# Part of the band in the image's own step, strided convolution ahead of attend, seven convolution units in the tail

## Chip, core and metric

One core of a Trainium2 chip runs the whole batch. The metric is the device time of one execution in microseconds, median over runs. All data are float32.

## What is computed

Input x is 8 images of 32 channels, 128 x 128. Two blocks are added to it in turn.

```python
x = x + L0(_gn(x))      # _gn: 32 groups of one channel: (v - mean) / sqrt(var + 1e-5)
x = x + L1(_gn(x))

def L0(x):              # attention over channels
    phi1 = softmax(conv1x1(x, w_phi) over the whole image).reshape(b, c, n)
    g1   = softmax(conv1x1(x, w_g) over the whole image).reshape(b, c, n)
    att  = einsum('bcn,bdn->bcd', g1, phi1)
    y    = einsum('bcd,bdn->bcn', att, conv1x1(x, w_theta).reshape(b, c, n))
    return conv1x1(y, w_mask)

def L1(x):              # a 3x3 kernel of its own for every image
    q, k = split(conv(x, w_qk, stride 3))          # each l2-normalised per image
    attn = correlations of padded q with k at 5 x 5 shifts
    ak   = conv(attn, weight);  ak = ak / norm(ak)
    kern = weight + ak * temperature
    return relu(conv(x, kern, padding 1))
```

## The kernel before

The kernel is written by hand, engine by engine, with semaphores; each engine runs its own program in order. `run_steps` calls ten steps. Step t works on three images at once: attention of image t, the kernel of image k = t-1, the convolution of image c = t-2. Step 0 has no kernel and no convolution (`kern`, `conv` False), step 1 no convolution, steps 8 and 9 no attention (`first` False); `ahead` tells that a next image's statistics are made.

An image lies in SBUF as 128 partitions: half of the rows (h), parity, channel. `x1` (three buffers) holds x after the first block. `band` (two slots by h) holds the normalised image with the neighbouring rows that a 3x3 convolution needs: of each half's 128 partitions 64 are its own rows, written by ScalarE's `normalise_band` (L1026), and 64 are halo rows that SP copies by DMA (`halos`, L327) from own rows. A band has 32 pairs of rows; a chunk of the convolution reads 4 pairs.

TensorE's program (`step`, L574) mixes in the convolution of image c: `conv_units` (L428) yields 24 units, 8 chunks of 3 columns of the kernel; a unit is two matmuls of 512 columns, which the trace shows as four. `fill(n)` issues the next n units wherever it stands, so units cover waits. A chunk starts when VectorE has emptied its bank (`finish(n)`, which adds the chunk to x1). Where a step has no convolution, `idle(n)` issues filler matmuls (L625) instead.

The order on TensorE in a steady step: logits in two groups (L490), the maximum over the image, units, `attend` (L541, waits for ScalarE's exponentials), `strided_conv` for q and k in two runs (L504) with the softmax denominator between, y1 (L665), the next image's mean, `turn` (transposes of q and k, L514), z (L675), `turn` of the halo rows of q, the norm of q and k (L688), four apply rounds (L557) whose results ScalarE writes to x1 (L1117), `correlate` (L524) and `correlate_last` (L530), `correlate_weight` (L460), `kernel_norms` (L468), the mean for the second group norm (L448), `place_kernel` (L476). From the correlations on, the kernel goes from engine to engine: ScalarE copies the sums (L1126) and squares (L1039), VectorE clamps the norm (L798), GpSimd takes the inverse root (L1143), VectorE makes `kern_sb` (L808), TensorE transposes it, VectorE and ScalarE copy it into `conv_w` (L817, L1044). Beside it run the statistics of x1 (L905), mean and variance (L762 to L766) and `neg_mr` (L1011), which `normalise_band` needs. This stretch, from the correlations to the next step's first units, is called the tail.

SP's program (`step`, L379) is one queue in order: the halos, four stores of the convolved image, the halo rows of q, the shifted copies of k, the load of image t+2. A wait holds all that stands behind it.

Of the kernel before, what the change touches and what calls it, by code (L numbers as in the profile page):

```python
# [28 lines left out]
ACT = mybir.ActivationFunctionType  # L29
AX = mybir.AxisListType  # L30

B, C, H, W = 8, 32, 128, 128
# [41 lines left out]
SHIFT_CUT = 112  # L74

# [13 lines left out]
def build(nc, x, consts, weights, out):  # L89
# [4 lines left out]
    with ExitStack() as ctx:  # L94
# [179 lines left out]
        def per(b, n, k):  # L274

            return b * n + k
# [34 lines left out]
        def _(sp):  # L311
# [15 lines left out]
            def halos(t, slot, order):  # L327


                b0, b1 = band[slot]  # L330
                g = PAIRS - 1
                copies = (
                    ((b0[64:96, 1:PAIRS], b0[32:64, 0:g]), (b0[96:128, 0:g], b0[0:32, 1:PAIRS]),
                     (b1[0:32, 0:1], b0[32:64, g:PAIRS])),
                    ((b1[0:32, 1:PAIRS], b1[96:128, 0:g]), (b1[32:64, 0:g], b1[64:96, 1:PAIRS]),
                     (b0[96:128, g:PAIRS], b1[64:96, 0:1])),
                )
                for h in order:
                    sp.wait_ge(band_own[h], per(t, 1, 1))
                    for dst, src in copies[h]:  # L340
                        sp.dma_start(dst, src).then_inc(band_halo, 16)
# [37 lines left out]
            def step(t, slot, conv=True, kern=True, first=True, ahead=True):  # L379
                k, c = t - 1, t - 2  # L380
                if kern and first:
                    halos(k, 1 - slot, (0, 1))
                elif kern:
                    sp.wait_ge(band_own[0], per(k, 1, 1))
                    sp.dma_start(band[1 - slot][0][96:128, 0:PAIRS - 1], band[1 - slot][0][0:32, 1:PAIRS]
                                 ).then_inc(band_halo, 16)
                if conv:
                    store(c, 0)
                if kern:
                    q_halos(k)  # L390
                if kern and first:
                    shift_k(k)
                if conv:
                    store(c, 1)
                if t + 2 < B:
                    sp.wait_ge(apply_bank, per(t, CHUNKS, CHUNKS))
                    load(t + 2, slot)
                if conv:
                    store(c, 2)
                    store(c, 3)  # L400
                if not (first or kern):
                    for s in range(3):
                        for n in range(STORES):
                            sp.wait_ge(stored[s][n], 64 * ((B - s + 2) // 3))
# [5 lines left out]
        def _(pe):  # L410
            def await_band(b):

                if b < B - 1:
                    pe.wait_ge(band_halo, per(b, 96, 96))
                else:
                    pe.wait_ge(band_halo, per(b, 96, 16))
                    for h in range(HALVES):
                        pe.wait_ge(band_own[h], per(b, 1, 1))
                        pe.wait_ge(band_copied[h], 1)
# [154 lines left out]
            def step(t, slot, conv=True, kern=True, first=True, ahead=True):  # L574
# [70 lines left out]
                fill(8)  # L645
                idle(7)
                if first:
                    attend(t)
                if kern:
                    if first:  # L650
                        pe.wait_ge(logit_out, per(t, CHUNKS, CHUNKS))
                    strided_conv(k, 1 - slot, (0,))
                if first:
                    pe.wait_ge(part_done, per(t, 1, 1))
                    nc.tensor.matmul(ps_den, const("ones"), part2[:], start=True, stop=True
                                     ).then_inc(den_done, 1)
                if kern:
                    strided_conv(k, 1 - slot, (1,))
                if not kern:
                    pe.wait_ge(weights_in, 16)  # L660
                    idle(1)
                if first:

                    pe.wait_ge(att_out, per(t, 1, 1))
                    nc.tensor.matmul(ps_y1, att_sb[:], weight("mask"), start=True, stop=True  # L665
                                     ).then_inc(y1_done, 1)
                if ahead:
                    column_mean(0, x_own, t + 1, x_mean)
                fill(2)
                if kern:  # L670
                    pe.wait_ge(qk_out, per(k, 2, 2))
                    turn(k, (0, 1), range(QB))
# [5 lines left out]
                fill(1)  # L678
                if kern:
                    pe.wait_ge(q_halo, per(k, 32, 32))  # L680
                    pe.wait_ge(q_dup, per(k, 2, 2))
                    turn(k, (2,), (-2, -1, QB, QB + 1))
                    fill(1)

                    if ahead:
                        pe.wait_ge(x_vareps, per(t + 1, 1, 1))
                    pe.wait_ge(qk_sq2, per(k, 1, 1))
                    nc.tensor.matmul(ps_nrm, const("ones"), sq2[:], start=True, stop=True  # L688
                                     ).then_inc(nrm_done, 1)
                    pe.wait_ge(turned_out, per(k, 2, 2))  # L690
                    if first:
                        pe.wait_ge(apply_ready, per(t, 1, 1))
                next(applied, None)
                next(applied, None)
# [9 lines left out]
                next(applied, None)  # L704
                if kern:
                    correlate_last()
                next(applied, None)
                if not first:
                    fill(1)
                if kern:  # L710
                    idle(1)
                    correlate_weight(k)
                    fill(1)
                    kernel_norms(k)
                    fill(1)
                if not kern:
# [15 lines left out]
        def _(dve):  # L732
# [111 lines left out]
            def step(t, slot, conv=True, kern=True, first=True, ahead=True):  # L844
# [86 lines left out]
                turn_logits(0)  # L931
# [4 lines left out]
                finish(1)  # L936
# [8 lines left out]
                if ahead:  # L945
                    dve.wait_ge(x_loaded[1 - slot], slot_loads(t + 1, 1 - slot))
                    x_stats_bn(1 - slot, range(0, 2))
                finish(4)
                if ahead:
                    x_stats_bn(1 - slot, range(2, 3))  # L950
# [27 lines left out]
                finish(5)  # L978
# [22 lines left out]
                finish(6)  # L1001
                if kern:
                    kernel_norm(k)
                    make_kernel(k)
                if first:
                    moments(1, t, y_link, y_mean, mean[1], y_vareps)
                if kern:
                    spread_kernel(k, 1 - slot)
                if first:
                    dve.wait_ge(y_rstd, per(t, 1, 1))  # L1010
                    V.scalar_tensor_tensor(neg_mr[:], mean[1][:], -1.0, rstd[1][:], ALU.mult, ALU.mult  # L1011
                                           ).then_inc(y_neg, 1)
                finish(7)
# [5 lines left out]
        def _(act):  # L1019
# [6 lines left out]
            def normalise_band(b, slot, halves):  # L1026

                act.wait_ge(x1_out, per(b, CHUNKS, CHUNKS))
                act.wait_ge(y_neg, per(b, 1, 1))
                if b >= 2:  # L1030
                    act.wait_ge(conv_bank, per(b - 2, CHUNKS, CHUNKS))
                for h in halves:
                    own_rows = slice(64 * h, 64 * h + 64)
                    A.activation(band[slot][h][own_rows, :, 1:1 + W], x1[b % 3][own_rows], ACT.Identity,  # L1034
                                 bias=neg_mr[own_rows], scale=rstd[1][own_rows]).then_inc(band_own[h], 1)
# [50 lines left out]
            def step(t, slot, conv=True, kern=True, first=True, ahead=True):  # L1086
                k, c = t - 1, t - 2
                if kern:
                    normalise_band(k, 1 - slot, (0, 1) if first else (0,))
# [32 lines left out]
                take_x1(2)  # L1122
                if kern:
# [14 lines left out]
        def _(pool):  # L1138
# [12 lines left out]
            def step(t, slot, conv=True, kern=True, first=True, ahead=True):  # L1151
                if ahead:
                    inverse_root(rstd[0][:], vareps[0][:], x_vareps, t + 1, x_rstd)
                if kern:
                    inverse_root(inv_nrm[:], nrm[:], nrm_max, t - 1, nrm_inv)
                    inverse_root(kinv[:], knrm[:], knrm_max, t - 1, knrm_inv)
                if first:
                    inverse_root(rstd[1][:], vareps[1][:], y_vareps, t, y_rstd)

# [76 lines left out]
```

## Time and profile before

| | us |
|---|---|
| median of 3 runs (lowest, highest) | 498.46 (497.98, 501.07) |
| the profiled execution, its own time | 496.74 |
| its span, first to last instruction | 494.9 |

| engine | busy us | share of the span |
|---|---|---|
| TensorE, matmul | 449.1 | 91% |
| VectorE | 294.3 | 59% |
| ScalarE | 205.3 | 41% |
| GpSimd | 25.1 | 5% |

All rows below are of the profiled execution, and times in it count from its first instruction. The clock that TensorE was granted is given as a share of 2.4 GHz (0.5 is 1.2 GHz).

### The profile page before, as it was taken

To read this page: it belongs to the slowest core of one execution; us is meant where nothing else is said; L and a number is where in the kernel's file an instruction comes from. 1 tells how busy PE (TensorE), PEld (TensorE's weight loads), DVE (VectorE), ACT (ScalarE), POOL (GpSimd) and SP (SyncE) were. 2 spreads that over 40 slices of the span, in tenths; PEclk is the share of its full clock that TensorE was granted. 3 is DMA by queue.
4 is the path that set the end of the run, shared out by engine and by line. 5 is a ranking of instruction groups with operands and counts; after the bars stand their busy time and mean duration, and the time that the engine had idled before them with its cause. 6 is when DMAs were issued, how large, how long until landed. Compare 5 with 4: busy or idle time off the path is not lost.

```text
span 494.9 us, 8369 instructions
## 1 busy us (share of the span) xinstructions
PE 449.1 (91%) x3388; PEld 188.1 (38%) x3388; DVE 294.3 (59%) x713; ACT 205.3 (41%) x403; POOL 25.1 (5%) x37
## 2 busy tenths in 40 slices
PE   5896998999988999799989999899889997789995
PEld 2352343624352334334352335243533443235431
DVE  6788774389347946686638844892578045823321
ACT  1043745364445625472527443644356153512100
POOL 1000001000010001000100010000100000000000
PEclk9999997999998999999998999999989998879998
DMA  8902932656187806791497329760529050502154
GB/s 238 197 0 60 216 67 76 127 107 151 39 191 166 192 4 170 171 201 45 111 221 170 87 64 210 163 152 27 137 57 199 3 153 7 119 9 44 44 110 102
DMA packets 51858, 56.98 MB, mean 115 GB/s; under 512 B 5686, under 2 KB 42444, under 8 KB 50892
## 3 DMA queue, kind: packets, MB, share of 16 engines
q1 hardware_dynamic: 51820, 56.45, 50.7%
q8 instruction: 26, 0.43, 0.4%
q14 instruction: 12, 0.10, 0.1%
HBM read 17.95 MB, written 16.78 MB: 70 GB/s over the span
## 4 chain that ended last, share of the span: by engine, by line
PE 76%; DVE 13%; ACT 7%; issue 2%; POOL 1%; ACTq 0%; POOLq 0%
PE conv_ps L438 33%; PE wide L504 12%; PE mats L524 6%; PE conv_ps L625 5%; ACT x L1117 4%; PE wide L557 4%; PE wide L490 3%; DVE bn L905 3%; PE mats L541 3%; PE wide L514 2%; PE mats L530 2%; DVE band L870 2%; PE conv_ps L453 2%; DVE kern_sb L808 1%; DVE conv_w L817 1%
## 5 line engine op out<-in xcount | busy, mean ns | idle before, releaser
L438 PE MATMUL conv_ps<-band,conv_w 128*64 128x512 f32 x768 | 187.8, 622 | 2.3 <-DVE conv_w L817 1.1
L438 PEld LDWEIGHTS conv_ps<-band,conv_w 128*64 128x64 f32 x768 | 50.6, 140 | 99.7 <-issue 82.9
L750 DVE SCALAR_TENSOR_TENSOR x<-conv_ps,x 128x512 f32<-128x512 f32 x64 | 43.7, 683 | 45.4 <-PE conv_ps L438 45.0
L905 DVE BATCH_NORM_STATS2 bn<-x 128x6 f32<-128x512 f32 x64 | 40.2, 682 | 50.5 <-ACT x L1117 50.3
L504 PE MATMUL wide<-band,weight_sb 128*64 128x462 f32 (+1 forms) x192 | 61.0, 780 | 3.8 <-DVE band L870 3.8
L1101 ACT ACTIVATE raw<-raw,neg_max 128x512 f32<-128x512 f32 x64 | 45.5, 711 | 43.9 <-DVE neg_max L939 38.6
L1034 ACT ACTIVATE band<-x,neg_mr,rstd 64x4096 f32<-64x4096 f32 x15 | 57.1, 3805 | 8.2 <-DVE neg_mr L1011 5.5
L1117 ACT ACTIVATE x<-wide,mean_x 128x512 f32<-128x512 f32 x64 | 39.7, 688 | 26.1 <-PE wide L557 25.2
L857 DVE TENSOR_SCALAR_CACHE_REDUCE raw<-wide 128x512 f32<-128x512 f32 x64 | 40.3, 686 | 6.5 <-PE wide L490 6.4
L1056 ACT COPY qk<-wide 128x168 f32<-128x168 f32 (+1 forms) x48 | 10.5, 291 | 77.6 <-PE wide L504 77.6
L776 DVE BATCH_NORM_STATS2 bn<-xin 128x6 f32<-128x512 f32 x64 | 39.6, 676 | 2.6 <-DMA xin<-x 2.6
L924 DVE STREAM_TRANSPOSE raw<-raw 128x1024 f32<-128x1024 f32 x32 | 39.5, 1234 | 0.1
L557 PE MATMUL wide<-xin,apply_w 64*32 64x512 f32 x512 | 34.5, 627 | 5.2 <-ACT x L1117 4.2
L625 PE MATMUL conv_ps<-const_sb 128*128 128x512 f32 x74 | 35.4, 612 | 0.0
L524 PEld LDWEIGHTS mats<-kT,qT 128*128 128x128 f32 x224 | 30.6, 190 | 5.7 <-issue 5.7
L524 PE MATMUL mats<-kT,qT 128*128 128x160 f32 x224 | 32.5, 303 | 0.0
L504 PEld LDWEIGHTS wide<-band,weight_sb 128*64 128x64 f32 x192 | 13.8, 149 | 34.2 <-issue 34.1
L793 DVE TENSOR_SCALAR xin<-xin,mean_x,rstd 128x1024 f32<-128x1024 f32 x32 | 24.8, 809 | 0.3
L490 PE MATMUL wide<-xin,weight_sb 32*32 32x512 f32 x512 | 21.5, 603 | 1.6 <-DVE xin L793 1.6
L1126 ACT ACTIVATE corr_sb<-mats,qk_scale 128x160 f32<-128x160 f32 x8 | 3.2, 394 | 47.4 <-PE mats L530 47.4
L1044 ACT COPY conv_w<-mats 32x96 f32<-32x96 f32 (+1 forms) x32 | 7.1, 269 | 34.5 <-PE mats L476 34.4
L1143 POOL TENSOR_TENSOR rstd<-vareps,half_power 128x1 f32<-128x1 f32 x16 | 8.8, 548 | 225.9 <-DVE vareps L766 225.9
(103 smaller groups left out, 361.9 us busy)
## 6 DMA issues: line engine op xcount, KB each, us to landing
out<-x SPq DMA_DIRECT2D x128, 128.0 KB, 2.5
band<-band SPq DMA_DIRECT2D x29, 503.8 KB, 6.2
xin<-x SPq DMA_DIRECT2D x28, 512.0 KB, 9.1
kT<-kT SPq DMA_DIRECT2D x14, 196.0 KB
kT<-kT_ends SPq DMA_DIRECT2D x14, 196.0 KB
xin<-x SPq DMA_DIRECT2D x8, 192.0 KB, 4.2
weight_sb<-weights SPq DMA_DIRECT2D x1, 816.5 KB, 8.3
xin<-x SPq DMA_DIRECT2D x4, 128.0 KB, 5.0
```

Of the source, the lines that this page charges most:

```text
L438: mm = nc.tensor.matmul(conv_ps[64 * h:64 * h + 64, c % CONV_BANKS, :], conv_w[slot][:, h, kw, :], band[slot][h][:, PPC * c:PPC * (c + 1), ...
L504: mm = nc.tensor.matmul(wide[64 * h:64 * h + 64, u, 0:n * Q2], w_qk[:, 2 * h + u, kw, :], band[slot][h][:, g0:g0 + 3 * (n - 1) + 1:3, 1 + ...
L524: nc.tensor.matmul(ps_corr, qT[:, h, hl:hl + 4, :], kT[:, :, h, hl, :], start=(n == 0), stop=(n == len(CORR_STEPS) - 1))
L557: mm = nc.tensor.matmul(wide[p0:p0 + C, 2 * (m % 2) + s, :], apply_w[64 * s:64 * s + 64, C * h:C * (h + 1)], rows[64 * s:64 * s + 64, 2 * ...
L625: nc.tensor.matmul(conv_ps[:, 0, :], ident, const_sb[:, 0:BANK], start=True, stop=True)
L750: V.scalar_tensor_tensor(y, conv_ps[:, c % CONV_BANKS, :].rearrange("p (g w) -> p g w", w=W), 0.0, y, ALU.max, ALU.add).then_inc(y_out, 1)
L776: ins = V.bn_stats(bn[0][:, c, :], xin[slot][:, c, :])
L857: V.tensor_scalar(raw[:, 1 + n // 2, BANK * (n % 2):BANK * (n % 2) + BANK], wide[:, n % 4, :], 0.0, None, ALU.add, ALU.max, accum_out=mx[: ...
L905: ins = V.bn_stats(bn[1][:, n, :], x1[t % 3][:, PPC * n:PPC * (n + 1), :])
L1034: A.activation(band[slot][h][own_rows, :, 1:1 + W], x1[b % 3][own_rows], ACT.Identity, bias=neg_mr[own_rows], scale=rstd[1][own_rows]).the ...
L1101: A.activation(logits[:, n, i], logits[:, n, i], ACT.Exp, bias=neg_max[:, i:i + 1], accum_out=part[:, i, n:n + 1]).then_inc(exp_done, 1)
L1117: A.activation(pairs[:, m, s], wide[:, n % 4, :].rearrange("p (a x) -> p a x", a=2), ACT.Identity, bias=mean_x[slot][:]).then_inc(x1_out, 1)
```

## The change

Each band is normalised in two parts. Part 0, pairs 0 to 15, is written at the end of the image's own step, the half h = 0 ahead of ScalarE's `spread_kernel` and h = 1 behind it; it waits until the convolution that still reads the slot has done five chunks. Part 1, pairs 16 to 31, is written at the head of the next step. The halo copies are cut likewise, ten per image instead of six. The last image's band stays whole.

On TensorE the strided convolution moves ahead of attend, the transposes move up, the mean for the second norm moves ahead of `kernel_norms`, and the units are dealt out anew: 5 instead of 8 ahead of the strided convolution, single units in the middle, 7 from the correlations on. On ScalarE the last x1 pieces move ahead of the correlation copies. On VectorE chunks are finished in other places and y's mean and `neg_mr` come ahead of the kernel. On GpSimd y's root comes ahead of the kernel's. On SP store 1 moves ahead of the copies for q and k.

The core of the diff:

```diff
 # SP: step
                 if kern and first:
-                    halos(k, 1 - slot, (0, 1))
+                    halos(k, 1 - slot, ((1, 0), (1, 1)))
...
                 if conv:
                     store(c, 0)
+                    store(c, 1)
                 if kern:
                     q_halos(k)
                 if kern and first:
                     shift_k(k)
-                if conv:
-                    store(c, 1)
...
                 if conv:
                     store(c, 2)
+                if ahead:
+                    halos(t, slot, ((0, 0),))
+                if conv:
                     store(c, 3)
+                if ahead:
+                    halos(t, slot, ((0, 1),))
 # TensorE: step
-                fill(8)
+                fill(5)
                 idle(7)
-                if first:
-                    attend(t)
                 if kern:
                     if first:
                         pe.wait_ge(logit_out, per(t, CHUNKS, CHUNKS))
-                    strided_conv(k, 1 - slot, (0,))
-                if first:
+                    strided_conv(k, 1 - slot)
+                if first:
+                    attend(t)
                     pe.wait_ge(part_done, per(t, 1, 1))
...
                 if kern:
-                    strided_conv(k, 1 - slot, (1,))
+                    pe.wait_ge(qk_out, per(k, 2, 2))
+                    turn(k, (0, 1), range(QB))
...
+                fill(1)
                 if first:
                     pe.wait_ge(att_out, per(t, 1, 1))
...
                 if ahead:
                     column_mean(0, x_own, t + 1, x_mean)
-                fill(2)
-                if kern:
-                    pe.wait_ge(qk_out, per(k, 2, 2))
-                    turn(k, (0, 1), range(QB))
+                if kern:
+                    pe.wait_ge(q_halo, per(k, 32, 32))
+                    pe.wait_ge(q_dup, per(k, 2, 2))
+                    turn(k, (2,), (-2, -1, QB, QB + 1))
+                fill(1)
...
                 if kern:
-                    idle(3)
-                if kern and first:
-                    next(applied, None)
-                    next(applied, None)
                     fill(1)
+                next(applied, None)
+                next(applied, None)
+                if kern:
+                    idle(2)
                 if kern:
                     pe.wait_ge(k_shifted, per(k, 128, 128))
                     correlate()
...
                     correlate_last()
...
+                fill(1)
+                if kern:
+                    correlate_weight(k)
+                if not kern:
+                    idle(3)
+                if first:
+                    column_mean(1, y_own, t, y_mean)
+                fill(1)
                 if kern:
                     idle(1)
-                    correlate_weight(k)
-                    fill(1)
+                    if first:
+                        pe.wait_ge(y_vareps, per(t, 1, 1))
                     kernel_norms(k)
-                    fill(1)
+                    fill(3)
                     idle(2)
-                if first:
-                    if kern:
-                        pe.wait_ge(knrm_max, per(k, 1, 1))
-                    column_mean(1, y_own, t, y_mean)
-                fill(2)
-                idle(1)
-                if kern:
                     place_kernel(k)
                 fill(CHUNKS * K)
 # ScalarE: step
                 if kern:
-                    normalise_band(k, 1 - slot, (0, 1) if first else (0,))
+                    normalise_band(k, 1 - slot, ((1, 0), (1, 1)) if first else ((2, 0),))
...
                 take_x1(2)
+                take_x1(3)
                 if kern:
                     act.wait_ge(qk_scaled, per(k, 1, 1))
...
-                take_x1(3)
                 if kern:
                     square_kernel(k)
+                if ahead:
+                    normalise_band(t, slot, ((0, 0),))
+                if kern:
                     spread_kernel(k, 1 - slot)
+                if ahead:
+                    normalise_band(t, slot, ((0, 1),))
```

## Rows read from the trace of the kernel before

**Rows 1.** Page: busy us, share, instructions by engine; the chain by engine.
```profile
PE 449.1 (91%) x3388; PEld 188.1 (38%) x3388; DVE 294.3 (59%) x713; ACT 205.3 (41%) x403; POOL 25.1 (5%) x37
...
PE 76%; DVE 13%; ACT 7%; issue 2%; POOL 1%; ACTq 0%; POOLq 0%
```

**Rows 2.** Windows, two steady steps: length, busy by engine, granted clock, DMA share, GB/s.
```profile
207.80:260.10 52.30, 49.13 (x412) 20.71 (x411) 34.25 (x87) 25.45 (x50) 3.04 (x4) 1.00 0.62 139
260.10:313.50 53.40, 50.19 (x413) 20.88 (x411) 34.36 (x87) 25.45 (x50) 3.04 (x4) 0.97 0.60 136
```

**Rows 3.** Chain that ended last: start, length, what; heads of steps 2 to 8.
```profile
103.02 2.80 PE conv_ps L438 x12
...
154.76 4.21 PE conv_ps L438 x12
...
210.67 1.69 PE wide L490 x32
...
264.62 1.07 PE wide L490 x32
...
365.85 4.49 PE conv_ps L438 x12
...
419.03 5.25 PE conv_ps L438 x12
```

**Rows 4.** Timeline, TensorE, step 4: start, length, line, count, idle before.
```profile
217.40 7.09 PE L438 MATMUL conv_ps<-band,conv_w 128*64 128x512 f32 x32
224.31 2.03 PE L541 MATMUL mats<-raw 128*64 128x64 f32 x64
226.18 3.89 PE L504 MATMUL wide<-band,weight_sb 128*64 128x462 f32 x12
...
236.13 0.99 PE L514 MATMUL wide<-const_sb,qk 128*128 128x128 f32 x7
...
239.87 1.08 PE L438 MATMUL conv_ps<-band,conv_w 128*64 128x512 f32 x4
...
243.75 2.25 PE L557 MATMUL wide<-xin,apply_w 64*32 64x512 f32 x32 [0.61 <-ACT x L1117]
...
253.06 0.41 PE L460 MATMUL mats<-corr_sb,weight_sb 128*96 128x96 f32 x2 [0.84 <-ACT corr_last_sb L1127]
...
256.86 0.39 PE L448 MATMUL cols<-own,const_sb 128*128 128x6 f32 x2 [0.26 <-DVE knrm L798]
258.57 0.47 PE L476 MATMUL mats<-const_sb,kern_sb 96*128 96x96 f32 x3 [1.32 <-DVE kern_sb L808]
```

**Rows 5.** Timeline, VectorE, step 4.
```profile
237.72 0.68 DVE L750 SCALAR_TENSOR_TENSOR x<-conv_ps,x 128x512 f32<-128x512 f32 x1
240.15 0.23 DVE L982 TENSOR_SCALAR sq<-const_sb,sq 128x2 f32<-128x2 f32 x1 [1.75 <-ACT raw L1076]
...
254.20 1.28 DVE L905 BATCH_NORM_STATS2 bn<-x 128x6 f32<-128x512 f32 x2 [6.62 <-ACT x L1117]
...
256.66 0.14 DVE L798 TENSOR_SCALAR knrm<-cols 96x1 f32<-96x1 f32 x1
```

**Rows 6.** Timeline, ScalarE, head of step 4.
```profile
208.10 7.64 ACT L1034 ACTIVATE band<-x,neg_mr,rstd 64x4096 f32<-64x4096 f32 x2 [0.42 <-issue]
```

**Rows 7.** Timeline, SP's queue, step 4: issues of the halo copies.
```profile
211.94 7.97 SPq L341 DMA_DIRECT2D band<-band  x6
```

**Rows 8.** Halo copies, line L341, one step: issue ns and landing, least, median, most.
```profile
L341 SPq DMA_DIRECT2D band<-band x6: 547/1110/1835, 211.9 to 218.1; - x6
...
DMA to landing us min/median/max: 4.2/5.9/6.3
```

**Rows 9.** Chain that ended last, step 1: apply rounds and fillers.
```profile
81.95 3.59 PE wide L557 x32
85.54 3.04 PE conv_ps L625 x6
88.58 1.88 PE wide L557 x32
```

More of the change, by code:

```diff
@@ L74 @@
 SHIFT_CUT = 112
+BAND_CUT = 16
 def columns(table):
@@ L330, in halos @@
                 b0, b1 = band[slot]
[L331 to L340, printed above, removed]
+                g, m = PAIRS - 1, BAND_CUT
+                copies = {
+                    (0, 0): ((b0[64:96, 1:m + 1], b0[32:64, 0:m]), (b0[96:128, 0:m - 1], b0[0:32, 1:m])),
+                    (0, 1): ((b1[0:32, 1:m + 1], b1[96:128, 0:m]), (b1[32:64, 0:m - 1], b1[64:96, 1:m]),
+                             (b0[96:128, g:PAIRS], b1[64:96, 0:1])),
+                    (1, 0): ((b0[64:96, m + 1:PAIRS], b0[32:64, m:g]), (b0[96:128, m - 1:g], b0[0:32, m:PAIRS]),
+                             (b1[0:32, 0:1], b0[32:64, g:PAIRS])),
+                    (1, 1): ((b1[0:32, m + 1:PAIRS], b1[96:128, m:g]), (b1[32:64, m - 1:g], b1[64:96, m:PAIRS])),
+                }
+                for part, h in order:
+                    sp.wait_ge(band_own[h], per(t, 2, part + 1))
+                    for dst, src in copies[part, h]:
                         sp.dma_start(dst, src).then_inc(band_halo, 16)
@@ L381, in step @@
                 if kern and first:
-                    halos(k, 1 - slot, (0, 1))
+                    halos(k, 1 - slot, ((1, 0), (1, 1)))
                 elif kern:
-                    sp.wait_ge(band_own[0], per(k, 1, 1))
+                    sp.wait_ge(band_own[0], per(k, 2, 1))
                     sp.dma_start(band[1 - slot][0][96:128, 0:PAIRS - 1], band[1 - slot][0][0:32, 1:PAIRS]
@@ L413, in await_band @@
                 if b < B - 1:
-                    pe.wait_ge(band_halo, per(b, 96, 96))
+                    pe.wait_ge(band_halo, per(b, 160, 160))
                 else:
-                    pe.wait_ge(band_halo, per(b, 96, 16))
+                    pe.wait_ge(band_halo, per(b, 160, 16))
                     for h in range(HALVES):
-                        pe.wait_ge(band_own[h], per(b, 1, 1))
+                        pe.wait_ge(band_own[h], per(b, 2, 1))
                         pe.wait_ge(band_copied[h], 1)
@@ L677, in step @@
                 fill(1)
-                fill(1)
                 if kern:
-                    pe.wait_ge(q_halo, per(k, 32, 32))
-                    pe.wait_ge(q_dup, per(k, 2, 2))
-                    turn(k, (2,), (-2, -1, QB, QB + 1))
-                    fill(1)
                     if ahead:
@@ L703, in step @@
                     correlate()
-                next(applied, None)
+                    correlate_last()
+                fill(1)
                 if kern:
[L706 to L709, printed above, removed]
+                    correlate_weight(k)
[4 more added lines that the diff above has]
+                fill(1)
                 if kern:
                     idle(1)
-                    correlate_weight(k)
-                    fill(1)
+                    if first:
+                        pe.wait_ge(y_vareps, per(t, 1, 1))
                     kernel_norms(k)
-                    fill(1)
-                if not kern:
+                    fill(3)
                     idle(2)
-                if first:
-                    if kern:
-                        pe.wait_ge(knrm_max, per(k, 1, 1))
-                    column_mean(1, y_own, t, y_mean)
-                fill(2)
-                idle(1)
-                if kern:
                     place_kernel(k)
@@ L930, in step @@
                     V.tensor_reduce(mx2[:], mx[:], AX.X, ALU.max).then_inc(max_own, 1)
-                turn_logits(0)
+                finish(1)
                 if first:
@@ L935, in step @@
                                     ).then_inc(max_across, 1)
-                finish(1)
+                turn_logits(0)
                 if first:
@@ L946, in step @@
                     dve.wait_ge(x_loaded[1 - slot], slot_loads(t + 1, 1 - slot))
[L947 to L950, printed above, removed]
+                    x_stats_bn(1 - slot, range(0, 3))
                 if first:
@@ L977, in step @@
                                            ).then_inc(apply_ready, 1)
-                finish(5)
+                finish(4)
                 if kern:
@@ L1000, in step @@
                     own_stats(1, y_link, y_own)
-                finish(6)
-                if kern:
-                    kernel_norm(k)
-                    make_kernel(k)
+                finish(5)
                 if first:
@@ L1007, in step @@
                 if kern:
-                    spread_kernel(k, 1 - slot)
+                    kernel_norm(k)
                 if first:
@@ L1012, in step @@
                                            ).then_inc(y_neg, 1)
+                if kern:
+                    make_kernel(k)
+                finish(6)
+                if kern:
+                    spread_kernel(k, 1 - slot)
                 finish(7)
@@ L1024, in setup, with normalise_band @@
                 A.activation(warm[:], half_power[:], ACT.Exp)
-            def normalise_band(b, slot, halves):
+            def normalise_band(b, slot, pieces):
                 act.wait_ge(x1_out, per(b, CHUNKS, CHUNKS))
                 act.wait_ge(y_neg, per(b, 1, 1))
-                if b >= 2:
-                    act.wait_ge(conv_bank, per(b - 2, CHUNKS, CHUNKS))
-                for h in halves:
+                for part, h in pieces:
+                    g0, g1, read = ((0, BAND_CUT, BAND_CUT // PPC + 1), (BAND_CUT, PAIRS, CHUNKS),
+                                    (0, PAIRS, CHUNKS))[part]
+                    if b >= 2:
+                        act.wait_ge(conv_bank, per(b - 2, CHUNKS, read))
                     own_rows = slice(64 * h, 64 * h + 64)
-                    A.activation(band[slot][h][own_rows, :, 1:1 + W], x1[b % 3][own_rows], ACT.Identity,
+                    A.activation(band[slot][h][own_rows, g0:g1, 1:1 + W], x1[b % 3][own_rows, g0:g1], ACT.Identity,
                                  bias=neg_mr[own_rows], scale=rstd[1][own_rows]).then_inc(band_own[h], 1)
@@ L1155, in step @@
                     inverse_root(inv_nrm[:], nrm[:], nrm_max, t - 1, nrm_inv)
-                    inverse_root(kinv[:], knrm[:], knrm_max, t - 1, knrm_inv)
                 if first:
                     inverse_root(rstd[1][:], vareps[1][:], y_vareps, t, y_rstd)
+                if kern:
+                    inverse_root(kinv[:], knrm[:], knrm_max, t - 1, knrm_inv)
             run_steps(setup, step)
```

## Prediction

> **What bounds the kernel now.** I read the busy shares first, then the chain that ended last, then the windows by step, and last the timelines of one step. TensorE is busy 91% of the span, and the chain runs on it for 76%; the rest of the chain is 13% VectorE and 7% ScalarE, in short pieces [rows 1]. A steady step holds the work of three images (attention of t, kernel of t-1, convolution of t-2) and takes 52.3 us, of which TensorE is busy 49.1 [rows 2]. So it is bound by TensorE plus the gaps in which TensorE waits for a chain on other engines. The first convolution of step 2 starts at 103.02 and that of step 8 at 419.03: six steps in 316.0 us, 52.7 each [rows 3].
>
> The gaps lie in two places. In the tail of a step (correlations, kernel norm, kernel, next logits) TensorE waits 0.84 for the copies of the correlation sums, 0.26 for the norm and 1.32 for the finished kernel, and in the apply rounds 0.61 for ScalarE [rows 4]: 3.03 a step, 18.2 in six. Behind the tail comes a second loss. At the head of three of the six steps the three convolution units take 4.21 to 4.49 instead of 2.80 [rows 3], and the step that begins so is granted a mean clock of 0.97 where its neighbour has 1.00 [rows 2]: after a tail of gaps and short matmuls the clock has fallen to 1.2 GHz. That is about 1.55 each, 4.65 in all. The steps with full clock lose something else: the second group of logits takes 1.69 instead of 1.07, because VectorE, late from the tail, has not emptied the banks [rows 3]; 0.62, twice, 1.24.
>
> **The change part by part.**
>
> Units kept for the tail. Of the 24 units of a convolution the old order has two left after the correlations, the new one seven: one over the copies, one over y's mean and variance, three over the kernel, two after the placing. A unit is 7.09/8 = 0.89 us in a row and 1.08 alone [rows 4]. The first 1.08 exceeds the 0.84 of the copies. From the norm's clamp on VectorE (256.66) to the placing (258.57) the kernel chain takes 1.91 [rows 4, 5]; three units are 2.86, so 0.9 is to spare. The two units after the placing (1.97) cover the spreading into conv_w, with the next logits behind them. If that cover failed, the 1.32 would come back. The new wait of TensorE, for y's variance ahead of the norm, holds everything behind it; it can be met because y's statistics no longer wait 6.62 for the last x1 pieces, which used to stand behind the correlation copies on ScalarE [rows 5] and now stand ahead of them. On GpSimd y's root now stands ahead of the kernel's; y's variance comes a unit ahead of the norm matmul, so it should be over when the kernel's is asked for. I book the four gaps as gone: 0.61 too, since a unit between the apply rounds gives ScalarE time. 18.2 us; with the gaps the fallen clock and late logits: 5.9.
>
> Strided convolution ahead of attend. Same instructions in another order: nothing by itself. Attend then runs up to 5.1 later than now (two strided runs of at most 3.89, less three units of 0.89), so the exponentials, done when it starts at 224.31 now [rows 4], are no wait. What the strided runs covered, the chain from denominator to att_sb, is now covered by the transposes (0.99) and one unit (1.08). What is late next is the norm of q and k: TensorE reaches it after three single units where it had five; VectorE must first do apply_w, a convolution chunk (0.68) and the product (0.23) [rows 5]. I count from the end of z: 0.35 + 0.68 + 0.23 with two hand-overs of 0.05 to 0.1, about 1.4, against one unit of 1.08: 0.3 of new wait, between 0 and 1. SP's order: store 1 goes ahead of the halo and shift copies of q and k; it waits for chunk 3, which TensorE still finishes before the strided runs, so it is issued while SP has nothing else.
>
> Two more groups of units a step cost 2 x (1.08 - 0.89) = 0.38. New costs 0.3 + 0.38 = 0.68, 4.1 in six steps; from 2.3 (no wait) to 8.
>
> Bands in two parts. ScalarE writes a half of 64 rows x 4096 in 7.64/2 = 3.82 [rows 6]; a part is half of that, 1.91, two of them now at the end of the image's own step. One stands ahead of ScalarE's spreading of the kernel and waits for y's root. Behind it wait the spreading, then conv_w, then the next convolution; the three units and the placing lie over it. The other stands behind the spreading. In the next step only (1,0) and (1,1) are left, so the last own rows are ready 1.91 earlier, about 213.8 on the clock of the profiled step. The strided runs begin 4.7 earlier (attend's 2.03 and three units), at 221.5 instead of 226.18 [rows 4]. The halo copies become ten instead of six, with the same bytes, which six move in 7.97 from the first issue to the end of the last; landing is 4.2 to 6.3 after an issue [rows 7, 8]. The two copies of the last part carry a quarter of them, 2 us at that rate, so they land at 218 to 221: hidden, though by less than now. Nothing stands ahead of them but the (0,1) and (1,0) copies. On SP halos(t) stands between stores 2 and 3; it delays store 3 only, which nobody awaits within the step. I book zero.
>
> The Trainium skill (DMA: Bandwidth & Descriptors, section Bandwidth) speaks against cutting copies up: it wants DMAs batched, as small ones reach a smaller share of peak. By a fixed cost for each added copy, of about 2 us in that page's fit (an estimate, and for the other issue path), four more in series would be 8 us a step. The row speaks for overlap: six copies are under way together, landing 5.9 after the issue at the median, the whole in 8 us [rows 7, 8].
>
> First and last steps. In step 1 the apply rounds run at half clock (3.59 against 1.88) and three filler matmul pairs take 3.04 [rows 9]; one is dropped, and the transposes and squares start sooner. Step 0 loses one filler ahead of the logits. I take 3.0 together, bounds 1 and 4.5. In step 8 VectorE's chain to the last image's band waits for the first three units, 5.25 at half clock against 2.80 [rows 3]; with the tail covered I take 2.0 of the 2.45.
>
> Sum: 18.2 + 5.9 - 4.1 + 3.0 + 2.0 = 25.0.
>
> Less a clock that now falls in the middle. The stretch from attend to the norm of q and k has three units where it had five, with transposes and 1-to-64-column matmuls between; a stretch like it without units is what stood before the half-clock rounds of step 1 [rows 9]. I take two falls in six steps at 1.5: 3.0. That leaves 22.0. The profiled execution took 496.74 (span 494.9 and 1.8 around it), so 474.7 on its scale. The runs' median is 498.46, 1.7 above, so **476.5**.
>
> **Rivals.**
>
> (a) The clock falls in the middle of every step. For: step 1. Against: in the six old steps the middle kept the full clock. Six falls at 1.5 are 9.0 instead of 3.0: 498.46 - 16.0 = 482.5. The Trainium skill (TensorE: Matmul & The Clock Gate, Part 4: PE-mode transpose) says that transposes don't bring the full clock, which would favour this case.
>
> (b) A new wait in the middle or ahead of the strided runs takes back 1.5 to 2 a step: the norm of q and k (bound 1 above), or halos that land at 221 and meet late stores. Six times 1.75 is 10.5: 487. Against: the slack counted above.
>
> (c) Slower: the halo copies become the bound. Eight of them now stand behind ScalarE's late parts on SP's queue. At the longest issue seen, 1.835, instead of half the median of 1.110 [rows 8], eight take 14.7 from about 210, the last lands 6.3 after its issue, at 229: 7.7 after TensorE needs it, or some 5.8 as ScalarE starts 1.9 earlier against the logits (two units stand after the placing). It turns to a loss where the wait exceeds the 3.3 saved a step; here 2.5 x 6 = 15 lost, less 5 gained at the ends: about 508. Against: the six issues take as long as their bytes, so halves should take half.
>
> (d) No change: the covered gaps appear elsewhere on TensorE. That needs another engine near its limit; VectorE is busy 59% and ScalarE 41% [rows 1]. 498.
>
> **How the numbers follow.** Forecast (0 to 3 falls, waits as counted) 0.60, its own range 472 to 479; (a) 0.17; (b) 0.12; (c) 0.04; (d) 0.04; more than forecast (no fall, no new wait, 4.5 at the start: 25.0 + 1.8 + 2.3 + 1.5 = 30.6, 468) 0.03. The range 467 to 487 holds the forecast, (a), most of (b) and the upper case. The runs of before spread over 3 us, so 1% is about what a measurement tells from no change. Faster by over 1%: 0.60 + 0.17 + 0.12 + 0.03 = 0.92, less 0.02 for (b) doubled: 0.90; within 1% 0.05; slower 0.05.
>
> **What would show it.** Right: periods near 49.5 between the steps' first convolutions; no wait of the placing for kern_sb, none of the correlation weights for the copies; the head's three units at 2.8; y's statistics free of the 6.62 wait; the strided runs with no wait for band. Wrong: an idle stretch ahead of the strided runs, named by a band copy (c, b); apply rounds at half clock (a); a wait of the norm matmul above 1 (b).

## The result, and the profile after

The changed kernel takes 463.77 us (median of 4 runs, 463.15 to 466.54) against 498.22 for the kernel before in the same comparison: a ratio of 0.9319, 95% interval 0.9254 to 0.9383. Forecast were 476.5 and a range from 467 to 487; the gain is 34.5, not 22, and the time lies below the range. The profiled execution has a span of 461.9, 33.0 less than before.

The page of the changed kernel: busy us with share, the granted clock of TensorE in 40 slices, the chain by engine (PE is TensorE, DVE VectorE, ACT ScalarE, POOL GpSimd, SPq the queue of SP).

```profile
PE 433.9 (94%) x3388; PEld 185.0 (40%) x3388; DVE 296.7 (64%) x713; ACT 211.1 (46%) x417; POOL 25.2 (5%) x37
...
PEclk9999999999999999999999999999999999889998
...
PE 79%; DVE 9%; ACT 4%; DMA 3%; issue 2%; SPq 1%; POOL 0%; ACTq 0%; POOLq 0%
```

Against [rows 1] TensorE has 15 us less of busy time for the same 3388 matmuls: no slower clock in the steady steps, and fewer bars (rows that merge several matmuls) that hold a wait inside. Three slices are below 9: two at the last image's strided convolution and the very last one, which were low before too.

Windows of two steady steps of the changed kernel, columns as in [rows 2]:

```profile
196.67:244.70 48.03, 47.84 (x422) 20.46 (x412) 34.75 (x86) 26.30 (x53) 3.05 (x4) 1.00 0.67 152
244.70:292.73 48.03, 47.84 (x421) 20.43 (x412) 34.75 (x86) 26.32 (x53) 3.05 (x4) 1.00 0.67 152
```

52.30 and 53.40 have become 48.03 each, of which TensorE is busy 47.84. Its timeline in one of these steps, with idle time in brackets:

```profile
209.97 7.29 PE L513 MATMUL wide<-band,weight_sb 128*64 128x462 f32 x24
217.08 2.04 PE L550 MATMUL mats<-raw 128*64 128x64 f32 x64
...
224.76 0.35 PE L693 MATMUL cols<-sq,const_sb 128*128 128x2 f32 x2 [0.19 <-DVE sq L979]
225.05 1.95 PE L566 MATMUL wide<-xin,apply_w 64*32 64x512 f32 x32
226.92 1.08 PE L447 MATMUL conv_ps<-band,conv_w 128*64 128x512 f32 x4
227.93 1.95 PE L566 MATMUL wide<-xin,apply_w 64*32 64x512 f32 x32
...
235.02 1.08 PE L447 MATMUL conv_ps<-band,conv_w 128*64 128x512 f32 x4
236.03 0.41 PE L469 MATMUL mats<-corr_sb,weight_sb 128*96 128x96 f32 x2
...
241.36 0.47 PE L485 MATMUL mats<-const_sb,kern_sb 96*128 96x96 f32 x3
241.76 1.94 PE L447 MATMUL conv_ps<-band,conv_w 128*64 128x512 f32 x8
```

The four gaps of [rows 4] are gone; the only one left is the 0.19 in front of the norm of q and k (L693). The strided runs start without a wait, and attend stands directly behind them. VectorE in the same step:

```profile
227.91 5.03 DVE L905 BATCH_NORM_STATS2 bn<-x 128x6 f32<-128x512 f32 x8
```

All eight chunks of y's statistics in one run, without the 6.62 of [rows 5]. The halo copies, issue and landing in one step (view and columns as in [rows 8]):

```profile
L346 SPq DMA_DIRECT2D band<-band x8: 513/594/2299, 198.3 to 205.0; - x8
...
DMA to landing us min/median/max: 3.0/3.7/4.2
```

The last of the smaller copies is issued at 205.0 and lands 3.7 later, at 208.7, with the strided runs at 209.97. The chain that ended last, heads of steps and the last image:

```profile
100.39 2.80 PE conv_ps L447 x12
...
196.74 2.73 PE conv_ps L447 x12
199.46 1.13 PE wide L499 x32
...
340.83 2.73 PE conv_ps L447 x12
...
402.14 8.36 PE wide L513 x24
```

No head of a step is at half clock any more, and the second logits take 1.13 instead of 1.69. Step 8 begins its units at 388.17, two units (1.94) after the start of the row here:

```profile
386.23 9.66 PE L447 MATMUL conv_ps<-band,conv_w 128*64 128x512 f32 x44
```

So the 33.0 of the span divide as follows: up to the first convolution 2.6 (103.02 to 100.39), six steps 28.2 (316.0 to 287.8), from step 8 to the end 2.1 (75.87 to 73.73). Booked were 3.0, 17.0 and 2.0. The miss lies wholly in the six steady steps, where the forecast was 18.2 + 5.9 - 4.1 - 3.0. That is 11.2 of the span; by the medians the gain is 12.5 above the forecast, as the profiled execution of the kernel before (496.74) was 1.5 below its median and the changed kernel's (463.69) was not.

### The profile page after: what moved, and what is told of

Same layout as the page of the kernel before. It is cut to its first block, busy times and chain, and to the rows that moved or that the text cites. A ratio compares the mean times of both kernels' runs of the same rounds, so it can differ in the third digit from the quotient of the medians.

```text
span 461.9 us, 8425 instructions
## 1 busy us (share of the span) xinstructions
PE 433.9 (94%) x3388; PEld 185.0 (40%) x3388; DVE 296.7 (64%) x713; ACT 211.1 (46%) x417; POOL 25.2 (5%) x37
## 4 chain that ended last, share of the span: by engine, by line
PE 79%; DVE 9%; ACT 4%; DMA 3%; issue 2%; SPq 1%; POOL 0%; ACTq 0%; POOLq 0%
PE conv_ps L447 35%; PE wide L513 13%; PE mats L533 7%; PE wide L566 5%; PE wide L499 3%; PE mats L539 2%; PE conv_ps L462 2%; PE mats L550 2%; DVE band L870 2%; PE wide L523 2%; PE conv_ps L634 2%; DVE x L750 1%; DMA qk<-qk 1%; ACT raw L1102 1%; DMA band<-band 1%
## 5 line engine op out<-in xcount | busy, mean ns | idle before, releaser
L447 PE MATMUL conv_ps<-band,conv_w 128*64 128x512 f32 x768 | 182.9, 603 | 1.5 <-DVE x L750 1.4
L447 PEld LDWEIGHTS conv_ps<-band,conv_w 128*64 128x64 f32 x768 | 47.7, 135 | 89.1 <-issue 77.5
L1035 ACT ACTIVATE band<-x,neg_mr,rstd 64x2048 f32<-64x2048 f32 (+1 forms) x29 | 62.5, 2156 | 15.5 <-issue 7.3
L513 PE MATMUL wide<-band,weight_sb 128*64 128x462 f32 (+1 forms) x192 | 59.5, 776 | 5.0 <-DVE band L870 3.8
L513 PEld LDWEIGHTS wide<-band,weight_sb 128*64 128x64 f32 x192 | 15.1, 149 | 46.1 <-issue 46.1
L566 PE MATMUL wide<-xin,apply_w 64*32 64x512 f32 x512 | 31.6, 596 | 1.8 <-ACT x L1118 1.1
L634 PEld LDWEIGHTS conv_ps<-const_sb 128*128 128x128 f32 x74 | 13.0, 190 | 17.2 <-issue 17.2
L956 DVE COPY sums<-cols 128x2 f32<-128x2 f32 x8 | 1.3, 159 | 27.8 <-PE cols L663 27.8
```

The costliest lines, as they stand in the source:

```text
L447: mm = nc.tensor.matmul(conv_ps[64 * h:64 * h + 64, c % CONV_BANKS, :], conv_w[slot][:, h, kw, :], band[slot][h][:, PPC * c:PPC * (c + 1), ...
L513: mm = nc.tensor.matmul(wide[64 * h:64 * h + 64, u, 0:n * Q2], w_qk[:, 2 * h + u, kw, :], band[slot][h][:, g0:g0 + 3 * (n - 1) + 1:3, 1 + ...
L566: mm = nc.tensor.matmul(wide[p0:p0 + C, 2 * (m % 2) + s, :], apply_w[64 * s:64 * s + 64, C * h:C * (h + 1)], rows[64 * s:64 * s + 64, 2 * ...
L634: nc.tensor.matmul(conv_ps[:, 0, :], ident, const_sb[:, 0:BANK], start=True, stop=True)
L1035: A.activation(band[slot][h][own_rows, g0:g1, 1:1 + W], x1[b % 3][own_rows, g0:g1], ACT.Identity, bias=neg_mr[own_rows], scale=rstd[1][own ...
```

## Experiments

Two questions are open: why a steady step gained more than was booked, and whether each part of the change is needed for it. A step's length is read from one transpose of the maximum to the next (48.03 in the changed kernel, 52.33 at full clock before). Ratios are to runs of the kernel before that were taken beside the experiments: their median is 498.29 for the first four experiments and 496.82 for the last four, so times of different groups compare within some 1.5 us.

**One unit between the apply rounds, in the kernel before.**

```diff
                 if kern and first:
+                    fill(1)
                     next(applied, None)
                     next(applied, None)
-                    fill(1)
```

> The kernel before, with one edit: the single convolution unit that stood behind the four apply rounds stands between the second and the third. Theory I (a gap costs what the timeline shows as TensorE's idle time): the 0.61 us in front of the third round goes in six steps, 3.7 us, so 494.5 by the median of 498.2, and 0.6 less from one steady step to the next at the same clock. Theory II (a gap costs more than it shows, as the matmuls around it also lose their overlap): rounds and unit take 3.76 + 1.01 in the changed kernel and 4.74 + 1.01 in the kernel before, so 0.98 a step and 5.9 in six, 492.3.

Measured: 489.62, ratio 0.9843 (0.9779 to 0.9906). Chain of this kernel, two maxima at full clock and the rounds between:

```profile
268.58 0.20 PE cols L638
...
293.91 1.88 PE wide L557 x32
296.80 1.88 PE wide L557 x32
...
319.91 0.20 PE cols L638
```

The step is 51.33, 1.00 less than 52.33: theory II. The chain of the kernel before shows where the other 0.4 was:

```profile
241.26 1.13 PE wide L557 x16
242.43 0.81 ACT x L1117 x2
...
243.59 1.28 ACT x L1117 x2
...
244.91 1.09 PE wide L557 x16
246.00 1.01 PE conv_ps L438 x4
```

From 241.26 to 246.00 the four rounds take 4.74. The timeline reports one idle of 0.61 and then a bar of 2.25 for matmuls that take 1.95 without a wait [rows 4]: a second wait for ScalarE lies inside the bar. The time fell by 8.7, more than six steps of 1.0. In this trace the half clock stands at two heads of steps (4.49, and 3.50 in part) where [rows 3] have three, and the nine units at the head of step 8 take 7.95 instead of 10.37; that the clock made up the rest was not forecast, and not tried by itself.

**The kernel's cover taken away.**

```diff
                 if kern:
-                    fill(1)
+                    fill(4)
                 next(applied, None)
...
                     kernel_norms(k)
-                    fill(3)
                     idle(2)
```

> The changed kernel, with one edit: the three units that cover the finished kernel go back, to between the second and third apply round, so only the placing of the kernel waits in the tail. Theory I (direct gap alone): the chain from the norm to the placed kernel, 1.9 to 2.0 us, lies open in six steps: 48.0 becomes about 50.0 each, and 463.8 becomes about 475.5; the clock stays full from the first step to the last image. Theory II (gap and clock): behind that gap the clock falls in some of the steps, the first three units of the next step then take 4.2 to 4.5 instead of 2.8, and with three falls the time is about 480. Rival: the kernel's chain is hidden elsewhere, within 2 us of the changed kernel.

Measured: 485.64, ratio 0.9768 (0.9717 to 0.9818), 21.9 above the changed kernel. TensorE's timeline:

```profile
198.27 0.47 PE L485 MATMUL mats<-const_sb,kern_sb 96*128 96x96 f32 x3 [1.96 <-DVE kern_sb L807]
198.67 3.43 PE L447 MATMUL conv_ps<-band,conv_w 128*64 128x512 f32 x8
...
405.11 9.66 PE L447 MATMUL conv_ps<-band,conv_w 128*64 128x512 f32 x44
```

The gap is 1.96, and the two units behind it take 3.43 instead of 1.94: half clock, mostly (granted 0.57 from 198.7 to 200.6). The step is 51.55, 3.52 longer, of which 1.96 is the gap and 1.5 the clock. The gap stands ahead of the placing in all six steps; the clock falls behind it in five, more often than theory II held, and not in the sixth (last row: 44 matmuls in 9.66, as in the changed kernel). So where the clock falls, the three units are worth nearly twice the wait that they cover.

**Bands whole again.**

```diff
-                    halos(k, 1 - slot, ((1, 0), (1, 1)))
+                    halos(k, 1 - slot, (0, 1))
...
-                if ahead:
-                    halos(t, slot, ((0, 0),))
...
-                    normalise_band(k, 1 - slot, ((1, 0), (1, 1)) if first else ((2, 0),))
+                    normalise_band(k, 1 - slot, ((2, 0), (2, 1)) if first else ((2, 0),))
```

> The changed kernel with its bands whole again: ScalarE writes both halves at the head of the next step, six halo copies, all else as in the changed kernel. Theory I (the parts are needed for the earlier strided convolution): the last half is written about 7.7 us after the spreading, at the place of 250.4 in the step that begins its units at 244.8, and its last copy lands 8 us later, at 258.5 to 259, where the strided runs want to start at 258.2: a wait of 0.3 to 1 us a step, so 466 to 470. Rival A: the landing is as in the kernel before, 6.3 after the last half, and all is hidden: 463 to 465, and the parts are worth nothing here. Rival B: the later band meets the next image's stores and the wait exceeds 2 a step: above 476.

Measured: 478.6, ratio 0.9631 (0.9595 to 0.9667). Chain and timeline of this kernel:

```profile
205.64 3.81 ACT band L1029
...
211.77 5.90 DMA band<-band
```

```profile
217.81 7.33 PE L507 MATMUL wide<-band,weight_sb 128*64 128x462 f32 x24 [1.66 <-DMA band<-band]
...
317.78 7.97 PE L507 MATMUL wide<-band,weight_sb 128*64 128x462 f32 x24 [1.87 <-DMA band<-band]
```

The last half is written at 209.45, its last copy lands 8.2 later, and the strided runs wait 1.66; a step is 49.88 at full clock, 1.85 longer. Theory I names the wait, but with 0.3 to 1 it is too small. In three of the six steps the wait is 1.87 to 2.40 and the strided runs behind it take 7.97 to 8.02, at a granted clock of 0.79; so the total falls in rival B's range, though only one wait exceeds 2. The parts are therefore needed here. In the kernel before, whole bands were no wait, with the strided runs later in the step [rows 4].

**No units in the middle.** The three `fill(1)` before y1, z and the norm are removed:

```diff
-                fill(5)
+                fill(8)
                 idle(7)
```

> The changed kernel with the three single units between attend and the norm of q and k moved ahead of the strided convolution, which then has eight. Theory I (gaps alone): the chain from denominator over att_sb, y1 and z waits 0.2 to 0.4 at each of its steps, and the norm waits about 1.9 for ScalarE's squares: 2.2 to 2.8 us a step, 477 to 481, at full clock. Theory II (gaps and clock, the fall that was forecast for the middle): after a middle without units the apply rounds run at half clock in some or all steps, as in step 1 of the kernel before; each fall costs 1.5 to 1.7 more, so 482 to 491 by two to six falls. Rival: no loss over 1 us a step, as the engines have time enough.

Measured: 481.44, ratio 0.9672 (0.9638 to 0.9707). The same two lines in two of its steps:

```profile
131.10 0.35 PE L690 MATMUL cols<-sq,const_sb 128*128 128x2 f32 x2 [1.77 <-DVE sq L976]
131.39 1.95 PE L566 MATMUL wide<-xin,apply_w 64*32 64x512 f32 x32
...
180.96 0.35 PE L690 MATMUL cols<-sq,const_sb 128*128 128x2 f32 x2 [1.58 <-DVE sq L976]
181.25 3.58 PE L566 MATMUL wide<-xin,apply_w 64*32 64x512 f32 x32
```

The first such step costs 1.83 (49.86), the others 3.13 (51.16), with the first rounds at half clock: five falls in six steps, theory II. The fall that was booked for the middle exists; it comes where no unit stands there, and with the three units it came in none of the six steps of the changed kernel. The Trainium skill (TensorE: Matmul & The Clock Gate, Part 4: PE-mode transpose) says that transposes don't bring the full clock; that agrees with the fall behind this stretch of transposes and short matmuls, though no run here parts the one from the other.

**Attend ahead of the strided convolution again.**

```diff
                 fill(5)
                 idle(7)
+                if first:
+                    attend(t)
...
-                    strided_conv(k, 1 - slot)
-                if first:
-                    attend(t)
+                    strided_conv(k, 1 - slot, (0,))
+                if first:
```

> The changed kernel with attend again ahead of the strided convolution and the denominator between its two runs. Theory I (the order serves the exponentials): attend stands 7 us earlier and waits for the last exponentials, which end about 2.6 after TensorE is there (212.7 against 210.1 in the step that begins its units at 196.7); behind the strided runs TensorE then waits 0.7 for ScalarE's copies of q and k and up to 0.9 for the halo rows of q: 2.3 to 3 us a step, so 478 to 482 at full clock. Theory II: the clock falls as well in the new gaps, 1.3 to 1.6 more for each fall, up to 490. Rival: the order alone is worth nothing, within 2 us of the changed kernel's 463.8.

Measured: 480.29, ratio 0.9662 (0.9600 to 0.9725); a step of 50.76, 2.73 longer, at full clock: theory I.

```profile
218.63 0.69 PE L550 MATMUL mats<-raw 128*64 128x64 f32 x16 [1.24 <-ACT raw L1105]
...
227.61 0.98 PE L523 MATMUL wide<-const_sb,qk 128*128 128x128 f32 x7 [0.73 <-ACT qk L1060]
```

Attend waits for the last exponentials, and the transposes for ScalarE's copies.

**The last x1 pieces behind the correlation copies again.**

```diff
                 take_x1(2)
-                take_x1(3)
...
                                  ).then_inc(corr_out, 1)
+                take_x1(3)
```

> The changed kernel with the last x1 pieces again behind the copies of the correlation sums on ScalarE. Theory I: y's statistics end about 4.1 after the correlations and the mean on TensorE, due 2.05 after them, waits about 2.1 a step: six steps 12.6, 476. Theory II: in that gap the clock falls too, up to 1.5 a step more, 485. Rival: the two units and the weight correlation cover it, 464 to 466.

Measured: 489.38, ratio 0.9853 (0.9776 to 0.9929).

```profile
247.73 0.39 PE L457 MATMUL cols<-own,const_sb 128*128 128x6 f32 x2 [1.79 <-DVE own L756]
...
249.69 4.01 PE L447 MATMUL conv_ps<-band,conv_w 128*64 128x512 f32 x12
```

The gap stands in all six steps. The first two are 50.06 and 50.23 (2.0 to 2.2 longer), the next 51.65, 51.65 and 53.30, where the three units behind the mean run at half clock, in part or whole (4.01 for 2.80 in the last row), as in the sixth: theory II, and beyond its figure. The first unit of step 2 also comes 4.7 later than in the changed kernel (105.09 for 100.39). Of all parts that were undone this small reordering on ScalarE costs most.

**Three units to the tail, all else as before.**

```diff
-                fill(8)
+                fill(5)
                 idle(7)
```

VectorE's chunks 4 and 5 are finished one place later, so that the order can run.

> The kernel before with three of the eight units ahead of attend moved to the tail, between the norm and the placing, and VectorE's chunks 4 to 6 finished where that order allows; strided convolution, bands and x1 pieces as before. Theory I (units cover only where they can be spared): attend starts 2.6 earlier and waits 2.4 for the last exponentials, which eats the 1.3 to 1.9 saved at the placing: 492 to 503, near the kernel before. Theory II (the tail alone makes the gain): placing gap 1.9 a step and three falls of the clock gone, 498.3 - 11.4 - 4.7 = 482.

Measured: 494.27, ratio 0.9936 (0.9904 to 0.9969): theory I.

```profile
226.30 0.69 PE L541 MATMUL mats<-raw 128*64 128x64 f32 x16 [1.24 <-ACT raw L1101]
...
258.10 0.39 PE L448 MATMUL cols<-own,const_sb 128*128 128x6 f32 x2 [0.87 <-DVE knrm L798]
```

The step is 52.57 where it was 52.33 at full clock: the placing no longer waits, attend does, and the mean behind the norm does. What is left of the gain comes from the clock, which in this trace is full at the heads of steps 3 to 7 (2.73 each).

**A version that is faster than both kernels.** VectorE makes the product ahead of chunk 4, and in the last image one large set of halo rows goes by DMA:

```diff
+                    sp.wait_ge(band_own[1], per(k, 2, 1))
+                    sp.dma_start(band[1 - slot][1][32:64, 0:PAIRS - 1], band[1 - slot][1][64:96, 1:PAIRS]
+                                 ).then_inc(band_halo, 16)
                     sp.wait_ge(band_own[0], per(k, 2, 1))
...
-                    copy_rows(bd[1][32:64, 0:PAIRS - 1, 1:1 + W], xs[64:96, 1:PAIRS], 64)
...
-                finish(4)
                 if kern:
                     dve.wait_ge(qk_sq, per(k, 1, 1))
                     V.tensor_scalar(sq2[:], const("qk_of"), sq[:], None, ALU.mult).then_inc(qk_sq2, 1)
+                finish(4)
```

> The changed kernel with two edits more. VectorE makes the product for the norm of q and k ahead of chunk 4, which takes away the wait of 0.19 in front of the norm: about 1 us in six steps. In the last image SP copies one of the two large halo rows sets of the second half by DMA from the own rows, which are ready 4.9 after the step's first chunk, instead of VectorE in 4.40: the strided runs, which begin at 402.1, begin when that copy has landed, about 6 later than the own rows, at 398 to 399. Theory: 463.8 - 1 - 3.5 = 459.3, with the half clock at the strided runs as now. Rival: two copies of 504 KB are under way at once and land at 401 to 402: 462.5.

Measured: 458.41, ratio 0.9224 (0.9160 to 0.9287); the changed kernel's runs lie at 463.15 and above, this one's at 460.54 and below. TensorE's timeline in the last image:

```profile
397.66 1.08 PE L450 MATMUL conv_ps<-band,conv_w 128*64 128x512 f32 x4 [1.38 <-DVE x L753]
398.61 7.33 PE L516 MATMUL wide<-band,weight_sb 128*64 128x462 f32 x24
```

The strided runs start at 398.61 without a wait and at full clock (7.33, where 8.36 was), and a steady step is 47.80 instead of 48.03. That the half clock would stay, as the expectation held, was wrong: it went together with the idle 3.80 that stood ahead of these runs.

## Why the prediction was wrong, point by point

**What bounds it: held.** TensorE plus the gaps in which it waits for a chain. The steps became as long as TensorE's work.

The mechanism of the gain was right; two terms of the sum were not: the gaps, booked at 2.97 net a step and measured at 4.27, and the falls of the clock in the middle, booked at 3.0 and measured at none.

**The gaps: the step that failed by size.** "0.84, 0.26, 1.32 and 0.61" were taken from the idle column, 2.97 net for a step at full clock with logits and new costs. Measured is 4.27, here by pieces, each read from start to start in the timelines of step 4 before and of the same step after, both at full clock:

| piece | booked | measured |
|---|---|---|
| apply rounds | 0.61 | 0.99 |
| copies of the correlation sums | 0.84 | 0.91 |
| norm, mean and placing | 1.58 | 1.80 |
| second logits and the head of the step | 0.62 | 0.70 |
| strided runs, attend, transposes, small matmuls | 0 | 0.33 |
| new wait of the norm | -0.30 | -0.26 |
| more groups of units | -0.38 | -0.20 |
| sum | 2.97 | 4.27 |

The idle column understates because a waiting matmul can be inside a merged bar (shown by the unit between the apply rounds, 1.00 for 0.61), and because the work on both sides of a gap loses its overlap (0.91 for the idle 0.84). The 0.33 is read from the rows and was not tried by itself. "If that cover failed, the 1.32 would come back" was too small as well: without the units the wait is 1.96, and the clock takes 1.5 more.

**The clock behind the tail: held.** 1.55 was booked for each of three falls. Steps that had one are 53.1 to 53.4 before, the others 52.3: one more, or 1.6 with the logits' 0.6 that only the others pay. Uncovering the placing brought the fall back with 1.5.

**"Two falls in six steps" in the middle: failed.** None came, which is 3.0 of the miss. The mechanism is real (no units, five falls), but three units were enough. The old middle had shown full clock through all steps; step 1, which I took as its like, had no unit at all. Together with six times 1.3 for the gaps this is 10.8 of the 11.2 missing in the steady steps; the other 0.4 stays open.

**Strided ahead of attend: held, and more.** "Nothing by itself" is true only of the sum; the order is what frees the three units. Kept in the tail of the kernel before they gain 0.6%; the changed kernel with attend first loses 16.5.

**Bands in two parts: booked at zero, held** as to the changed kernel (208.7 against 209.97, a slack of 1.3 where 0.5 to 3.5 was counted), and now shown to be worth 14.8 against whole bands. Copies cut in two land in 3.7 at the median where whole ones took 5.9, and the issue takes 0.594 for 1.110. The Trainium skill (DMA: Bandwidth & Descriptors, section Bandwidth) wants DMAs batched, with figures for HBM to SBUF; copy by copy the trace agrees, as some 250 KB land in 3.8 to 3.9 at the median and 504 KB in 5.9. The cost in series that was held against the parts did not come, since the copies overlap: eight are issued in 7.24, and the last has landed 10.4 after the first issue.

**First steps and step 8: held**, 2.6 for 3.0 and 2.1 for 2.0. One thing was not foreseen: in step 1 ten halo copies leave SP one behind another and the strided runs wait 1.21 for the last.

**The rivals.** (a) did not come, but is what the middle does without units; (b) came at 0.19 where 1.5 to 2 were allowed; (c) is refuted by the issues, eight in 7.24 where it had 14.7; (d) by the result. The case "more than forecast" had 0.03 and its bound, 468, was formed from the same too small gaps.

## What to carry to other kernels

Read what a wait costs from the distance between starts along the chain, compared with the same instructions where nothing waits, and not from the idle column alone. Work that covers a wait on TensorE can be worth more than the wait, if the stretch behind it then stays at full clock. Cover must be spared somewhere: the same three units gained almost nothing until another engine's work had been given time by a reordering, and until the data for that reordering came earlier.

## What the runs showed of the hardware that was not expected

The full clock held through a 6 us stretch of transposes, short matmuls and three single units in every step, but in five of six not through the same stretch without units (3.58 for 1.95). In the tail, a gap of 1.96 at the placing was followed by half clock in five steps of six, one of 1.79 at the mean in four of six, and one of 1.87 to 2.40 ahead of the strided runs in three, while 1.64 to 1.85 there was followed by full clock in the other three. Attend's wait of 1.24 and the transposes' 0.73, with the dense strided runs between them, were followed by full clock in every steady step. So the same gap in the same place did not always have the same outcome; what decides it was not found out here.
